# Gathers of 125 rows, with three rows per tile fetched by SyncE

**Profile.** How to read it: one execution, slowest core, us unless ns; L and a number is a source line. 1 busy time by engine, 2 the same in 40 slices (tenths; PEclk the granted TensorE clock), 3 DMA queues, 4 the chain that set the end, 5 groups by cost and what they waited for, 6 DMA issues and landing times.

```text
span 3968.6 us, 49046 instructions
## 1 busy us (share of the span) xinstructions
PE 2297.6 (58%) x13733; PEld 2223.9 (56%) x13733; DVE 1136.5 (29%) x3456; ACT 700.6 (18%) x1851; POOL 2994.1 (75%) x3133
## 2 busy tenths in 40 slices
PE   4955556555555555555555555555555555555555
PEld 4855555555555555555555555555555555555555
DVE  6422222222222222222322222222222222222222
ACT  5211111111111111111111111111111111111111
POOL 7777777777777777777777777777777777777776
PEclk8555555555555555555555555555555555555555
DMA  5222222222222222222222222222222222222221
GB/s 156 63 54 54 60 56 54 54 54 54 59 57 54 54 54 54 56 61 54 53 54 53 54 54 62 55 54 54 54 54 61 56 54 54 54 54 58 58 54 42
DMA packets 172671, 228.08 MB, mean 57 GB/s; under 512 B 112523, under 2 KB 112523, under 8 KB 164526
## 3 DMA queue, kind: packets, MB, share of 16 engines
q1 hardware_dynamic: 58596, 121.06, 13.9%
q0 software_dynamic: 100000, 102.60, 11.8%
q10 hardware_dynamic: 14058, 4.23, 0.9%
HBM read 218.05 MB, written 9.60 MB: 57 GB/s over the span
## 4 chain that ended last, share of the span: by engine, by line
POOL 72%; issue 24%; PE 2%; POOLq 1%; DVE 0%; ACT 0%; DMA 0%; DVEq 0%; ACTq 0%
POOL G L353 71%; POOL raw L353 1%; PE ps L866 1%; POOLq L375 1%; PE ps L853 1%; POOLq L376 0%; PE ps L820 0%; POOLq L384 0%; ACT acc L446 0%; PE ps L831 0%; DVE raw L598 0%; DMA raw<-x,idx 0%; DMA G<-message_table,idx 0%; DMA idx<-src_t 0%; PE ps L890 0%
## 5 line engine op out<-in xcount | busy, mean ns | idle before, releaser
L353 POOL DMA_INDIRECT G<-message_table,idx x3075 | 2930.1, 953 | 937.0 <-issue 936.7
L866 PE MATMUL ps<-W_edge,ea 65*128 65x64 f32 x6250 | 1456.0, 420 | 1192.1 <-DMA ea<-edge_t 1191.6
L866 PEld LDWEIGHTS ps<-W_edge,ea 65*128 65x128 f32 x6250 | 1396.5, 331 | 1213.9 <-issue 1213.9
L853 PE MATMUL ps<-hot,S 128*65 128x32 f32 x6250 | 796.8, 295 | 412.1 <-DVE S L671 411.7
L853 PEld LDWEIGHTS ps<-hot,S 128*65 128x65 f32 x6250 | 751.2, 230 | 458.0 <-DVE S L671 458.0
L483 ACT ACTIVATE E<-Z,ln_alpha 128x320 f32<-128x320 f32 x625 | 350.8, 561 | 3208.3 <-DVE Z L669 3206.2
L669 DVE TENSOR_TENSOR Z<-G,ps 128x320 f32<-128x320 f32 x615 | 299.5, 487 | 1873.0 <-DMA G<-message_table,idx 1104.7
L671 DVE SCALAR_TENSOR_TENSOR S<-E,ps 128x320 f32<-128x320 f32 x625 | 304.8, 488 | 606.9 <-ACT ps L484 606.9
L484 ACT ACTIVATE ps<-Z 128x320 f32<-128x320 f32 x625 | 263.1, 421 | 0.0
L662 DVE TENSOR_TENSOR hot<-iota,dstl 128x160 f32<-128x160 f32 x625 | 204.4, 327 | 28.6 <-issue 25.1
L654 DVE TENSOR_TENSOR acc<-acc,ps 65x32 f32 x625 | 115.0, 184 | 233.8 <-issue 232.9
(11 more groups left out here) (85 smaller groups left out, 523.2 us busy)
## 6 DMA issues: line engine op xcount, KB each, us to landing
ea<-edge_t SPq DMA_DIRECT2D x125, 800.0 KB
G<-message_table,idx POOLq DMA_INDIRECT x3075, 2.4
hx<-normed SPq DMA_DIRECT2D x125, 25.0 KB
hx<-x SPq DMA_DIRECT2D x125, 25.0 KB
out<-o_st ACTq DMA_DIRECT2D x125, 25.0 KB
idx<-src_t SPq DMA_DIRECT2D x125, 12.5 KB, 1.7
dstl<-dst_t SPq DMA_DIRECT2D x1, 1562.5 KB, 15.6
x_sb<-x SPq DMA_DIRECT2D x2, 672.0 KB
```

The source lines that it names most:

```text
L353: pool.indirect_dma_start(dst_rows, None, table, bass.IndirectOffsetOnAxis(idx[par][:, tile:tile + 1], 0)).then_inc(signal, 16)
L853: last = mm(agg_ps((par + q + 1) % 2), S[:, pq, t, :], hot[:, pq, t, :], start=(t == 0), stop=(t == GT - 1))
L866: last = mm(z_ps(slot)[:, t * D:(t + 1) * D], ea[par][0:D + 1, e0:e0 + TILE], W_edge[:, :], start=True, stop=True)
```

**Timings so far.**

| | before |
|---|---|
| median of three runs | 3953.55 us (3950.97 to 3954.53) |
| span of the profiled execution | 3968.6 us |
| GpSimd busy | 2994.1 us, 75% |
| TensorE busy | 2297.6 us, 58% |
| VectorE busy | 1136.5 us, 29% |
| ScalarE busy | 700.6 us, 18% |
| DMA, mean over the span | 57 GB/s |

**Reference program.**

```python
h = jnp.maximum(_layernorm(x, axis=-1), 0.0)
out = jnp.concatenate([h[src], edge_attr], axis=1)
out = jax.nn.selu(out @ W1a + b1a) @ W1b + b1b
summed = segment_sum(out, dst, num_segments=12500)
counts = segment_sum(ones, dst, num_segments=12500)
mean = summed / jnp.maximum(counts, 1.0)[:, None]
g = jnp.concatenate([h, mean, u[0] for every node], axis=1)
return x + jax.nn.selu(g @ W2a + b2a) @ W2b + b2b
```

**Modification.** In groups 0 to 3 of a chunk, tiles 0 to 3 (16 of 25 tiles), the indirect DMA takes the first 125 indices. The other three rows, on partitions 125 to 127, are fetched by SyncE: a list of 48 row numbers per chunk is loaded into one partition, 12 numbers at a time are read into registers, and each row is copied by a DMA of its own. VectorE waits for both semaphores before it uses such a group.

```diff
+SQ, ST, SR = CG - 1, GT - 1, 3
+LISTED = SQ * ST * SR
...
+            def load_list(c, par):
+                sp.dma_start(listed_i[par][:, :], src_rows[bass.ds(c, 1), :]).then_inc(listed_in[par], 16)
+
+            def list_values(par, part):
+                at = part * (ST * SR)
+                _, values = nc.values_load_multi_w_load_instructions(
+                    listed_i[par][0:1, at:at + (ST * SR)], [mybir.EngineType.SP], min_val=0, max_val=NODES - 1,
+                    skip_runtime_bounds_check_because="src holds rows of x")
+                return values
+
+            def fetch_rows(q, s, listed):
+                for t in range(ST):
+                    for r in range(SR):
+                        e = TILE - SR + r
+                        sp.dma_start(G[e:e + 1, s, t * D:(t + 1) * D],
+                                     P_dram[bass.ds(listed[t * SR + r], 1), :]).then_inc(row_in[s], 16)
...
                 load_nodes(c - 2, par, hx_in[par])
+                sp.wait_ge(listed_in[par], lists * 16)
+                sp.sem_inc(rows_step, 1)
+                for q in range(SQ):
+                    if waits:
+                        sp.wait_ge(zg_ok, c * CG + (q + 1 - RING))
+                        sp.sem_inc(rows_step, 1)
+                    fetch_rows(q, par * CG + q, list_values(par, q))
+                if next_list:
+                    load_list(c + 2, par)
...
-            def gather(dst_rows, table, par, tile, signal):
+            def gather(dst_rows, table, par, tile, signal, rows=TILE):
                 pool.indirect_dma_start(dst_rows, None, table,
-                                        bass.IndirectOffsetOnAxis(idx[par][:, tile:tile + 1], 0)).then_inc(signal, 16)
+                                        bass.IndirectOffsetOnAxis(idx[par][0:rows, tile:tile + 1], 0)).then_inc(signal, 16)
...
                     for t in range(GT):
-                        gather(G[:, s, t * D:(t + 1) * D], P_dram, par, q * GT + t, g_in[s])
+                        rows = TILE - SR if q < SQ and t < ST else TILE
+                        gather(G[0:rows, s, t * D:(t + 1) * D], P_dram, par, q * GT + t, g_in[s], rows)
...
                     dve.wait_ge(g_in[par * CG + q], gathers(c, par) * (16 * GT))
+                    if q < SQ:
+                        dve.wait_ge(row_in[par * CG + q], gathers(c, par) * (16 * ST * SR))
```

More of the change, by code:

```diff
@@ L64, with build @@
 QT = 4
+SQ, ST, SR = CG - 1, GT - 1, 3
+LISTED = SQ * ST * SR
 M = NODES // CHUNKS
 assert M * CHUNKS == NODES and M <= 128
-def build(nc, x, src_t, dst_t, dst_first, edge_t, u0, W1a, b1a, W1bT, b1b, W2a, b2a, W2b, b2b, out):
+def build(nc, x, src_t, src_rows, dst_t, dst_first, edge_t, u0, W1a, b1a, W1bT, b1b, W2a, b2a, W2b, b2b, out):
     P_dram = nc.dram_tensor("message_table", (NODES, D), F32, kind="Internal").ap()
@@ L92, in build @@
         idx = [sb(f"idx{b}", [128, CHUNK_TILES], I32) for b in range(2)]
+        listed_i = [sb(f"listed_i{b}", [1, LISTED], I32) for b in range(2)]
         G = sb("G", [128, RING, GT * D])
@@ L188, in build @@
         g_in = [sem(f"g_in{s}") for s in range(RING)]
+        row_in = [sem(f"row_in{s}") for s in range(RING)]
+        listed_in = [sem(f"listed_in{b}") for b in range(2)]
         slot_taken = sem("slot_taken")
+        rows_step = sem("rows_step")
         z_ok = sem("z_ok")
@@ L299, in _, with step @@
                                  ).then_inc(p_out[k % 2], 16)
-            def step(c, par, n, waits=True, next_idx=True):
+            def step(c, par, n, lists, waits=True, next_idx=True, next_list=True):
                 if next_idx:
@@ L319, in _ @@
             sp.wait_ge(h_out, LCHUNKS * 32)
-            step(2, 0, 0, waits=False, next_idx=False)
+            load_list(2, 0)
+            load_list(3, 1)
+            sp.wait_ge(p_out[0], 32 * ((LCHUNKS + 1) // 2))
+            sp.wait_ge(p_out[1], 32 * (LCHUNKS // 2))
+            step(2, 0, 0, 1, waits=False, next_idx=False)
             sp.wait_ge(g_in[CG - 1], 16 * GT)
             load_idx(4, 0)
[L323 to L327, removed]
+            step(3, 1, 0, 1, waits=False, next_idx=False)
+            with sp.Fori(0, (CHUNKS - 7) // 2) as i:
+                step(i * 2 + 4, 0, i + 1, i + 2)
+                step(i * 2 + 5, 1, i + 2, i + 2)
+            step(CHUNKS - 3, 0, (CHUNKS - 5) // 2, (CHUNKS - 3) // 2)
+            step(CHUNKS - 2, 1, (CHUNKS - 3) // 2, (CHUNKS - 3) // 2, next_list=False)
+            step(CHUNKS - 1, 0, 0, (CHUNKS - 1) // 2, next_idx=False, next_list=False)
             for m in (CHUNKS - 2, CHUNKS - 1):
@@ L950 @@
         "src_t": np.ascontiguousarray(a(src).reshape(TILES, TILE).T),
+        "src_rows": np.ascontiguousarray(a(src).reshape(CHUNKS, CG, GT, TILE)[:, 0:SQ, 0:ST, TILE - SR:].reshape(CHUNKS, LISTED)),
         "dst_t": np.ascontiguousarray(a(dst).reshape(TILES, TILE).T),
```

**After the run.** Change in run time: +13.1%.

The changed kernel takes 4469.26 us (4467.43 to 4469.94, three runs) against 3953.55: a ratio of 1.1305, 95% interval 1.1289 to 1.1321. It is 516 us slower, outside the predicted range.

The account below looks back on a forecast made before the run. GpSimd's gathers bounded the kernel at 31.4 us per chunk; SyncE was to become the bound at 30.2. 123 chunks x 1.1 us = 135 us less than 3953.55 gave about 3820 us, between 3450 and 4300.

Parts of the forecast that it names:

- I expect fewer shares to be cheaper, by some 0.1 to 0.3 us a gather: GpSimd's 125-row gathers: a smaller fixed part from dividing over fewer engines, worth 1.6 to 4.8 us per chunk.
- The division: Gathers' DMA queue: the largest number of engines up to 16 that divides the rows, 5 for 125.
- The term for rows alone: GpSimd's 16 short gathers per chunk: if 953 ns go by rows, 22 ns each, 0.36 us per chunk, 44 us in all.
- The bound: SyncE, at 30.2 us per chunk, was to replace GpSimd, at 31.4 us before, as what sets the pace.
- 48 rows were put at 27.8 us: SyncE's single-row transfers in a chunk: 48 x 0.58 us, from a 0.48 us pitch and the extra for register addresses.
- The hope that reading the registers hides: On SyncE, reading the row numbers into registers was assumed to add no time to the 30.2 us per chunk.
- The other loads: SyncE's loads of a chunk beside the row transfers: 2.4 us of its 30.2 us.
- The subtraction: GpSimd's 31.4 us per chunk before against SyncE's 30.2 after, taken as 1.1 us over 123 chunks: 135 us less.
- The rival named for a slower kernel: SyncE: reading 48 values adds 0.1 us each, 35 us per chunk, rows late, about 4400 us; chance of slower 0.42.

**Why the prediction was wrong.**

- **The main cause.** A gather of 125 rows occupies GpSimd for 1.206 us where one of 128 takes 0.953. There are 1968 of them: 1968 x 0.253 = 498 us, of the 499 us between the profiled spans and the 516 between the timed medians. With the 125-row gathers alone, and none of SyncE's transfers, the kernel took 4471.0 us against 3956.0; with the transfers alone, and full gathers, 3949.5. So the price is in the row count, not in the work that was moved.
- **What failed: "I expect fewer shares to be cheaper, by some 0.1 to 0.3 us a gather".** This is the step that turned a gain into a loss: a gather of 125 rows was forecast at 0.1 to 0.3 us less than one of 128 and took 0.25 us more. The division was foreseen rightly: 125 rows went to 5 engines, 25 each, as the trace's packets show (five of 4096 and five of 2304 bytes per gather), and the packets of two kernels with 28 different row counts come out exactly by the same division. That agrees with the Trainium skill, page "DMA: Bandwidth & Descriptors", section "Why a DMA increments its semaphore by 16 and not by 1", whose rule, the largest number up to 16 that divides the outer sizes, makes 5 engines of 125. The sign of its effect was wrong. In two kernels that gave each of a chunk's 25 gathers its own row count, GpSimd's time grows with the largest share, by about 13 ns per row of it: 0.96 us for 128 rows on 16 engines (8 each), 1.21 for 125 on 5 (25 each), 1.31 for 124 on 4 (31 each), 1.68 for 122 on 2 (61 each) and 2.56 for 127 on one. Equal shares cost nearly the same whatever the total: 31 rows took 1.27 us and 124 rows 1.31. The 11 engines without rows still got packets of 64 and 36 bytes, so fewer engines saved no entries. That GpSimd writes an entry for all 16 engines at each step of the largest share fits these packets and the slope (13 ns for 16 entries), but was not shown by itself: the share and the number of entries, 16 times the share, never came apart.
- **The term for rows alone, 22 ns per gather and 44 us in all, was too large by much.** It shared the 953 ns out over the rows. With 16 engines, 128, 112, 96 and 64 rows took 956, 963, 939 and 919 ns: halving the rows saves 37 ns, which makes an estimated 2 ns for three rows. Moving 48 rows of a chunk from three tiles, which then gathered 112, gave 3956.5 us against 3956.0.
- **The bound was forecast wrongly too.** SyncE was to take over with 30.2 us per chunk. GpSimd set the pace before and does after: its gathers fill a chunk's 35.4 us, and in the chunk looked at SyncE waits for them 8.2 us of it. Even with full gathers beside the transfers, SyncE waited 4.4 us of a chunk of 31.2. Its work was overstated: 48 rows were put at 27.8 us, 0.58 each, and took 23.12. Within a group of 12 the rows follow each other at 0.41 us. The hope that reading the registers hides did not come true: 1.5 to 1.7 us pass from row to row where the next twelve values are read. The other loads, put at 2.4 us, take 3.4 to 3.6 us up to the first row, the first twelve register reads included. The subtraction had a slip of its own: 31.4 less 30.2 is 1.2 us per chunk, not 1.1, which would have made 3806 us of the 3820.
- **The rival named for a slower kernel missed as well.** It had a time near the measured one (about 4400), from SyncE needing 35 us per chunk, and that nearness is chance: SyncE's work for a chunk took 27.2 us (35.4 less 8.2). VectorE does wait for the rows (1217 us of its idle time ended so), but GpSimd waited 0.6 us for VectorE in the whole run, so that wait lies off the path.

**What to carry to other kernels.**

Before a few rows are cut from an indirect DMA, factor the new count. In these gathers of 256-byte rows what counted on GpSimd was the share of one engine, with the largest number of engines up to 16 that divides the rows: 128, 112 or 96 are good counts where 125 and 127 are bad ones. A gather has a large fixed part (0.86 us for 16 rows, 0.96 for 128), and a pause of 0.30 us follows it, so in this kernel fewer gathers would pay, which no run tried, and shorter ones hardly do. A change that makes the bounding instruction "smaller" is best tried alone first; one kernel with a menu of sizes, each on a source line of its own, prices them all in one trace.

**What the runs showed of the hardware that was not expected.**

- 127 rows cost 2.7 times as much on GpSimd as 128 (2558 and 956 ns), and fewer than 16 engines cost some 30 ns beside the share (120 rows 988 ns, 128 rows 956, both with 8 per engine).
- A single-row transfer with a register address costs SyncE 0.41 us, and 0.48 with the register reads shared out (48 in 23.12 us). Nearly 6000 of them beside the gathers did not slow the gathers.
- With the transfers alone added, the profiled gathers took 946 ns on average instead of 953, and the kernel was 0.17% faster (0.9983, interval 0.9974 to 0.9993). The gathers' difference goes with what VectorE does at the moment. In the kernel before, the 231 gathers that began while VectorE compared `iota` with `dstl` to make `hot` took 1040 ns on average, nearly all others 944. With the transfers, VectorE waits for the rows and makes `hot` at other moments: only 75 gathers then began during it (991 ns on average), and the others took 944 again. That is 19 of the 20 us between the gathers' totals. This is a coincidence in time in two traces; no run moved that comparison alone. The profiled execution of the kernel before was also some 15 us longer than its timed ones; between the timed medians the gain is 6.5 us.
